# Vision tower on one core: the key projection of an image in one piece, directly in front of its query projection

### What does this kernel compute?

```python
h = _layernorm(x, ln1_g, ln1_b)
q = (h @ Wq).reshape(Bb, Ss, H, Dh)       # Bb = 16 images, Ss = 256 tokens, Dd = 256, H = 16, Dh = 16
k = (h @ Wk).reshape(Bb, Ss, H, Dh)
v = (h @ Wv).reshape(Bb, Ss, H, Dh)
scores = jnp.einsum('bqhd,bkhd->bhqk', q, k) / jnp.sqrt(jnp.float32(Dh))
attn = jax.nn.softmax(scores, axis=-1)
ctx = jnp.einsum('bhqk,bkhd->bqhd', attn, v).reshape(Bb, Ss, Dd)
x = x + ctx @ Wo
# then layernorm, the router's top two of eight experts, and the experts
```

### What was edited?

`project_k(n2)` moves from between `first(4)` and `maximum_rows(n1, 0)` to behind `second(5)`, where `project_k_low(n2)` and `project_q(n2)` already stand. The twelve matmuls of the key projection then run in one piece, with the twelve of the query projection directly behind them. Between `first(4)` and `second(5)` only `maximum_rows(n1, 0)` is left (two small transposes). No instruction is added or removed, and the orders of the other engines stay as they are. The two images projected ahead of the rounds keep their order.

```diff
             first(4)
+            if is_image(n1):
+                maximum_rows(n1, 0)
+
+            second(5)
             if is_image(n2):
                 project_k(n2)
-            if is_image(n1):
-                maximum_rows(n1, 0)
-
-            second(5)
-            if is_image(n2):
                 project_k_low(n2)
                 project_q(n2)
             first(5)
```

More of the change, by code:

```diff
@@ L2090, in image_round @@
             first(4)
-            if is_image(n2):
-                project_k(n2)
             if is_image(n1):
@@ L2097, in image_round @@
             if is_image(n2):
+                project_k(n2)
                 project_k_low(n2)
```

### What does the profiler show before the change?

One profiled execution on the slowest core, in us unless ns is written; L12 is line 12 of the kernel. 1 busy time (PEld: TensorE's weight loads), 2 busy tenths in 40 slices (PEclk: granted clock), 3 DMA queues, 4 the chain that ended last, 5 costly groups with the idle time before them and its releaser, 6 DMA issues.

```text
span 1061.2 us, 24826 instructions
## 1 busy us (share of the span) xinstructions
PE 926.2 (87%) x7797; PEld 668.5 (63%) x7798; DVE 726.0 (68%) x1896; ACT 505.3 (48%) x1041; POOL 533.4 (50%) x637
## 2 busy tenths in 40 slices
PE   6889988999999999998774259999999999999994
PEld 5666544555555555554342148888888888888883
DVE  6887778788878887788889934645455555545462
ACT  3477766677767776676652022322223232323220
POOL 7211112566665665656665034555555565656543
PEclk9889998889988998899985579999999999999997
DMA  8000212333323332333352323443434423444430
GB/s 259 1 1 27 66 42 72 101 92 102 101 73 85 105 98 76 101 102 101 102 131 57 35 62 66 75 74 66 74 65 69 71 53 69 74 74 71 73 53 4
DMA packets 118308, 80.26 MB, mean 76 GB/s; under 512 B 64576, under 2 KB 110944, under 8 KB 118112
## 3 DMA queue, kind: packets, MB, share of 16 engines
q1 hardware_dynamic: 96656, 53.88, 18.7%
q0 software_dynamic: 20240, 24.77, 14.8%
q10 hardware_dynamic: 1344, 0.74, 0.3%
HBM read 35.00 MB, written 22.84 MB: 55 GB/s over the span
## 4 chain that ended last, share of the span: by engine, by line
PE 65%; DVE 21%; issue 6%; ACT 4%; POOL 1%; DMA 1%; ACTq 1%; POOLq 0%; SPq 0%; DVEq 0%
PE acc L2269 20%; PE big L2259 19%; PE big L1945 5%; PE acc L2004 5%; DVE work L1381 5%; PE py L1937 2%; PE py L1906 2%; DVE work L1610 2%; PE px L1875 2%; DVE work L1265 2%; PE big L1821 1%; PE big L1828 1%; PE px L1883 1%; PE px L1867 1%; DVE work L1402 1%
## 5 line engine op out<-in xcount | busy, mean ns | idle before, releaser
L1172 ACT ACTIVATE work<-big,work 128x256 f32<-128x256 f32 x312 | 122.5, 476 | 285.9 <-DVE work L1706 265.0
L2259 PE MATMUL big<-work,expert_w 128*128 128x256 f16 x1872 | 212.6, 274 | 14.0 <-DMA work<-work 13.5
L2269 PE MATMUL acc<-expert_w,work 128*128 x1872 | 213.6, 274 | 10.2 <-DVE work L1706 8.5
L2269 PEld LDWEIGHTS acc<-expert_w,work 128*128 128x128 f16 x1872 | 180.6, 98 | 42.6 <-issue 20.0
L2259 PEld LDWEIGHTS big<-work,expert_w 128*128 x1872 | 183.9, 98 | 36.5 <-issue 14.4
L1381 DVE TENSOR_REDUCE work<-big 128x4 f32<-128x1024 f32 x128 | 155.8, 1217 | 66.1 <-PE big L1945 66.0
L768 POOL DMA_INDIRECT out<-work,sidx x78 | 140.4, 1799 | 50.3 <-POOL sidx L765 34.2
L1726 DVE SCALAR_TENSOR_TENSOR work<-acc,work 128x256 f32<-128x256 f32 x78 | 34.2, 480 | 183.4 <-PE acc L2269 183.4
L1945 PE MATMUL big<-work 64*128 64x256 f16 x1024 | 104.6, 291 | 31.7 <-ACT work L933 13.2
L759 POOL DMA_INDIRECT work<-m_rows,gidx x78 | 78.8, 1010 | 44.9 <-POOL gidx L756 33.0
L1945 PEld LDWEIGHTS big<-work 64*128 64x128 f16 x1024 | 31.0, 96 | 107.8 <-issue 59.0
(11 more groups left out here) (319 smaller groups left out, 1542.8 us busy)
## 6 DMA issues: line engine op xcount, KB each, us to landing
work<-in_L_ffn_W SPq DMA_DIRECT2D x64, 256.0 KB, 3.1
work<-expert_w SPq DMA_DIRECT2D x96, 128.0 KB, 2.1
out<-expert_w SPq DMA_DIRECT2D x16, 256.0 KB, 2.2
out<-expert_w POOLq DMA_DIRECT2D x16, 256.0 KB, 5.2
m_rows<-work SPq DMA_DIRECT2D x16, 256.0 KB, 2.8
expert_w<-in_x SPq DMA_DIRECT2D x3, 1024.0 KB, 16.4
work<-m_rows,gidx POOLq DMA_INDIRECT x78, 2.8
work<-work SPq DMA_TRANSPOSE x78
```

Of the source, the lines that this page charges most:

```text
L1172: last = s.activation(hf[:, f, :], big[:, half, k * TT:(k + 1) * TT], ACT.Gelu_apprx_tanh, bias=b1e[:, bass.ds(e * FC + f, 1)], scale=1.0 ...
L2259: last = t_.matmul(dst, w[:, bass.ds(e * (NC * F) + (c * F + f * P), P)], x[:, c, :], start=(n == 0 and c == 0), stop=(n == 2 and c == NC ...
L2269: last = t_.matmul(acc[:, 2 * t, :], x[:, f, t * P:(t + 1) * P], w[:, bass.ds(e * (FC * D) + f * D, D)], start=(f == 0 and n == 0), stop=( ...
```

### How long did it take before?

| | |
|---|---|
| time, median of 3 runs | 1068.59 us (1066.63 to 1069.98) |
| the profiled execution: its own time, its span | 1063.25 us, 1061.2 us |
| busy: TensorE (PE), VectorE (DVE), ScalarE (ACT), GpSimd (POOL) | 926.2, 726.0, 505.3, 533.4 us |
| mean granted clock of TensorE | 0.912 |
| chain that ended last | PE 65%, DVE 21%, issue 6%, ACT 4% |

### What happened to the run time?

The edit cost 2.8% of the run time.

The changed kernel took 1092.66 us, the median of 4 executions (1091.04 to 1093.91), against 1067.61 us for the kernel before beside it: a ratio of 1.0281 (95% interval 1.0238 to 1.0324), 25 us slower. The prediction was 1078 us with a range up to 1087 us.

What follows compares the result with a forecast made beforehand. TensorE, together with VectorE, was taken to bound the 14 rounds; 6 x 0.99 + 6 x 0.59 = 9.5 us slower gave 1078 us, range 1071 to 1087 us.

Steps and rivals of the forecast that it cites:

- the clock's course: Across the rounds: a shifted pattern of pauses could put five rounds more at the higher clock, 16 us back, or get worse.
- free in the pause: Before step 5's second scores: the eight high-half key matmuls cost nothing in TensorE's 1.01 us wait for ScalarE, in twelve rounds.
- the waits that they fill: Between second scores and query projection: in six rounds some 0.4 us of waits for GpSimd's low halves or VectorE's residual.
- The price of the work: Behind step 5's second scores: eight matmuls cost 0.99 us in six rounds and 0.59 in six, 9.5 us in all.
- rounds at 0.83: Rounds at a granted TensorE clock of 0.83 of full speed, said to take 3.2 us more than those at 0.94.
- the upper bound: Whole kernel: top of the predicted range, 1087 us; the chance of slower was given as 0.86.

### Why the prediction missed: the work was priced well, the clock's course was not in the sum

**The main cause.** The changed kernel was 25 us slower (1092.66 against 1067.61 us) because all four timed executions ran on a course, the long one, on which TensorE stays at 1.2 GHz for 10.2 us of every round but the first and the last two, where the kernel before has 3.4, 3.4, 10.2 and 6.8 us in four rounds. The rounds were seen in the profiled one of the four; the others had the same granted clock, 0.890 to 0.893, and times within 3 us. In twelve further executions the same kernel took 1064 to 1075 us ten times (the quick course, clock 0.908 to 0.919) and 1093 to 1095 us twice. The two courses are one program with one order of work, so the some 24 us between them are the clock's, and not the moved matmuls'. The profiled executions agree: from spans and mean clocks the kernel before had 2 x (1 - 0.912) x 1061.2 = 187 us at half clock, the changed one 2 x (1 - 0.893) x 1091.0 = 233 us. The 46 us more cost about 23 us, an estimate that takes TensorE to set the pace there; the moved matmuls make up the rest of the 30 us between the two spans.

**What the prediction had right.** It said that the eight matmuls of the high key half were free in the pause in front of step 5's second scores, since ScalarE's exponentials end that pause, and that behind it they would be paid for, less the waits that they fill. The pause ended with the same exponentials as before (1.92 us of idle time in it instead of 1.01, as foreseen), and the query projection started 1.65 us behind the second scores instead of 1.17 or 0.77. The direction and the place were right.

**The price of the work was a little too high.** It was given as 0.99 us for eight matmuls, 0.59 where something was already waiting, 9.5 us in all. The timelines show 0.88 and 0.48 us, from start to start, which makes 6 x 0.88 + 6 x 0.48 = 8.2 us: a row's duration contains the modelled tail of its last matmul, so 8/12 of a duration overstates eight of them. On the quick course the changed kernel cost 1.0047 times the time of before (1.0018 to 1.0076), 5 us. The clock accounts for most of the difference: those ten executions had a median clock of 0.9125 and the kernel before beside them one of 0.910, an estimated 0.0025 x 1069 = 2.7 us given back. Four rounds in a row show how: they took 112.6 us (30.22, 27.55, 27.47, 27.40) against 112.7 us before (27.10, 27.01, 30.20, 28.42). The rounds with 3.4 us at half clock were longer by 0.3 to 0.5 us, the one with 10.2 us was as long as before, and the round with 6.8 us had turned into one with 3.4. Whole executions differ more than that: the one with these four rounds had a span of 1071.9 us, 10.7 us above that of the kernel before.

**The step that failed.** The prediction named the clock, with rounds at 0.83 that cost 3.2 us more than those at 0.94, but treated it as noise that might move either way: nothing in the sum, and a few us in the range. It also looked for the cause in the pause, which grows longer, and not in the length of the round. If every one of twelve rounds takes 30.7 us instead of a mean of 112.7 / 4 = 28.2 us, that is 12 x 2.5 = 30 us with the moved work in it, far above the upper bound. Rows for such a case were there: the kernel before had rounds of 27.0, 28.4 and 30.2 us with the same matmuls, with 3.4, 6.8 and 10.2 us at half clock. That the change would bring the worst of them into every round could not be read from these rows.

**How the long course holds itself.** The clock falls once in a round, behind the same stretch of small matmuls (the splat output, the router's tokens and logits), and its distance from the next one followed the slow stretch in both kernels: 27.3 us after one of 3.4 or 6.8 us, 30.7 us after one of 10.2 us. In the kernel before it fell 12.3, 12.6 and 13.1 us behind step 5's second scores in three rounds in a row and stayed down for 3.4, 10.2 and 6.8 us. The falls were 27.3 and 30.7 us apart and the rounds 27.0, 30.2 and 28.4 us long; the two differ by 0.3 to 1.1 us, so the place wanders and no length repeats for long. On the long course of the changed kernel the fall comes 13.2 us behind the second scores, the clock stays down for 10.2 us, the round takes 30.71 to 30.73 us and the next fall comes 30.72 to 30.73 us after the last, at the same place. A round with 10.2 us at half clock took 30.20 us before, with its fall 12.6 us behind the second scores; the 0.5 us that the moved matmuls add put the same work 0.5 us later, at 13.2, and make the round as long as the distance of the falls. The trace shows it settling there: a round of 29.99 us with the fall at 12.4 us, then 30.68 with the fall at 13.1, 30.70, 30.71 and 30.72. With only four of the eight matmuls moved, such a round took 30.31 us, the next fall came 0.41 us later in its round and its slow stretch was of 6.8 us: the kernel left the pattern again. That the equality is what keeps the course is read from these traces; no run changed the length of the round by other means. The long course appeared only in kernels with all eight matmuls added behind the wait (the changed one, and those with four or eight overwritten ones in the pause as well; none of ten with twelve): in 12 of their 47 executions, and in none of 89 others, among them ten with four added.

**The emptied pause.** That the pause without its eight matmuls keeps the clock down was the first theory for the outcome, and in that part it fell: with eight matmuls put back into the pause, 4 of 11 executions still took 1092 to 1094 us, with rounds equal to the changed kernel's to the tenth of a us. It does not look harmless either. With the eight matmuls left out of both places the kernel was 1.54% slower than before (1078 to 1084 us) though it had less to do: in six of fourteen rounds the clock fell a second time, 1.4 to 1.9 us behind the pause. In the changed kernel the moved matmuls stand at just that place, and the regular rounds of its traces have one fall only; the second round of its quick execution had a fall there too, 1.3 us behind the pause. And with four overwritten matmuls in the pause of the changed kernel, beside it, the quick executions took 0.9996 times the time of before (0.9971 to 1.002) instead of 1.0047, at a median clock of 0.917 instead of 0.9125, though the same eight matmuls stood behind the wait.

**The phase.** The Trainium skill, "TensorE: Matmul & The Clock Gate", section "What's actually happening", says that the window in which the clock's monitor watches TensorE runs freely and isn't reset by a kernel's start, so that the same kernel meets it in a different phase from run to run. The traces agree in so far as executions of one program took both courses, near 1067 and near 1093 us; that the phase at the start picks the course no run here shows. What the traces show is an early difference: in two long executions (the changed kernel, and that with eight overwritten matmuls in the pause) the fall in the second round came 12.4 us behind the second scores and lasted 10.2 us; in two quick ones (with four and with twelve) it came at 12.2 us and lasted 3.4 us.

**What stays open.** Why all four executions of the first measurement took the long course and two of twelve later ones did; with a chance of 2 in 12 each, four of four would be very rare, so something differs between the measurements that no trace here shows. The experiments were measured on three chips, with eight overwritten matmuls in the pause on one, with twelve on another, with four and with none on the third, so chip and filling are mixed. Whether filling the pause lowers the share of long executions (0 of 10 with twelve matmuls in it, 4 of 11 with eight, 2 of 10 with four, 6 of 16 with none) can't be told from so few.

### What carries over to other kernels?

In a kernel of equal rounds whose engine clock falls once a round, compare the round's length with the distance of the falls before pricing a change: a round that comes to equal it can keep the worst pattern for good, and half a us a round then costs 2.5. The equality is the reading of this case's traces, not a tested rule. When equal rounds of one trace differ by the length of their slow stretch, take "every round like the longest" as a case with a price of its own, not as width of the range. And when a change moves the time by more than its work can explain, time it in more executions and in a second measurement: four that agree within 3 us can all sit on one of two courses.

### What did the runs show of the hardware that was not expected?

Taking eight matmuls (0.88 us of work) out of every round made the kernel 1.54% slower, with a lower clock (0.892 to 0.896 instead of 0.897 to 0.917 in the kernel before beside it). The clock falls in stretches in which TensorE counts as busy for most of the time: of the 13.2 us ahead of the fall in the changed kernel it was busy for 12.2, and the longest pause of the round, 1.52 us, is not followed by a fall in its regular rounds. In the regular rounds of the kernel before and of the changed one the slow stretches came in three lengths only, 3.4, 6.8 and 10.2 us, and the next fall 27.3 us after one of the first two, 30.7 us after the third. The changed kernel's rounds reached that last distance in the third round and kept it within 0.05 us for nine rounds.
